# A graph network on one core: dense rows by coefficients, and a second pair of stage buffers

**Trace summary.** How to read it: one execution, slowest core, us unless ns; L and a number is a source line. 1 busy time by engine, 2 the same in 40 slices (tenths; PEclk the granted TensorE clock), 3 DMA queues, 4 the chain that set the end, 5 groups by cost and what they waited for, 6 DMA issues and landing times.

```text
span 3375.5 us, 45018 instructions
## 1 busy us (share of the span) xinstructions
PE 1880.4 (56%) x13086; PEld 1507.2 (45%) x13086; DVE 2379.4 (70%) x4849; ACT 940.6 (28%) x1914; POOL 1752.2 (52%) x1788
## 2 busy tenths in 40 slices
PE   7997677884888544535554555444344443514211
PEld 6776455554777444434443444333234343413211
DVE  7887888882555777788988989888798887212213
ACT  7775222220111222222322323222222222101000
POOL 7774366766677600043634335353443333777774
PEclk9998788886999555555555555555555555555555
DMA  2342344435332444333223233332323223212100
GB/s 61 76 99 66 95 109 107 105 97 178 81 82 71 104 141 131 115 130 106 76 89 109 85 105 93 100 94 70 100 80 98 74 68 92 73 46 67 31 24 10
DMA packets 258229, 298.67 MB, mean 88 GB/s; under 512 B 152882, under 2 KB 192164, under 8 KB 257958
## 3 DMA queue, kind: packets, MB, share of 16 engines
q1 hardware_dynamic: 164502, 187.61, 19.0%
q0 software_dynamic: 52416, 51.15, 7.8%
q10 hardware_dynamic: 41168, 58.36, 5.2%
HBM read 174.60 MB, written 126.49 MB: 89 GB/s over the span
## 4 chain that ended last, share of the span: by engine, by line
DVE 34%; PE 21%; issue 20%; POOL 13%; DMA 5%; ACT 4%; SPq 1%; DVEq 1%; POOLq 0%; ACTq 0%
POOL shared L677 8%; POOL out L681 5%; PE ps L1774 5%; DVE uns L1616 3%; PE ps L1783 3%; DVE same L1314 3%; PE ps L1790 3%; DVE late L1717 2%; DVE same L1192 2%; PE ps L1880 1%; DVE lns L1424 1%; PE ps L1914 1%; DMA shared<-d_zero 1%; DVE same L1198 1%; PE ps L1910 1%
## 5 line engine op out<-in xcount | busy, mean ns | idle before, releaser
L677 POOL DMA_INDIRECT shared<-d_table,pidx x560 | 624.3, 1115 | 320.6 <-issue 167.3
L1955 PE MATMUL ps<-shared,same_s 128*128 128x48 f32 (+1 forms) x1792 | 411.3, 416 | 264.1 <-ACT same_s L1074 264.1
L1955 PEld LDWEIGHTS ps<-shared,same_s 128*128 128x128 f32 x1792 | 391.6, 330 | 275.9 <-issue 268.3
L677 POOL DMA_INDIRECT shared<-in_node_table,idx x392 | 409.8, 1045 | 132.1 <-issue 118.5
L825 POOL COPY pidx<-ptr 128x14 int32 x48 | 16.4, 341 | 760.8 <-DVE shared L1467 397.8
L1945 PE MATMUL ps<-same,shared 128*48 (+3 forms) x1792 | 156.0, 220 | 448.8 <-DVE shared L1467 448.8
L1945 PEld LDWEIGHTS ps<-same,shared 128*48 128x48 f32 (+1 forms) x1792 | 150.9, 196 | 509.6 <-issue 509.6
L1783 PE MATMUL ps<-same 128*128 128x512 f16 (+1 forms) x1176 | 286.5, 408 | 75.4 <-DVE same L1304 44.7
L1040 ACT ACTIVATE late<-late 128x672 f32<-128x672 f32 x266 | 201.4, 761 | 450.2 <-DVE late L1611 225.0
L1774 PE MATMUL ps<-same 128*128 128x128 f16 x4116 | 247.3, 221 | 15.6 <-issue 9.1
L681 POOL DMA_INDIRECT d_sorted<-shared,idx x196 | 217.1, 1107 | 66.0 <-issue 51.7
(11 more groups left out here) (246 smaller groups left out, 3920.5 us busy)
## 6 DMA issues: line engine op xcount, KB each, us to landing
same<-d_hilo SPq DMA_DIRECT2D x112, 224.0 KB, 3.7
d_table<-late SPq DMA_DIRECT2D x60, 343.0 KB, 2.4
late<-in_x_dense ACTq DMA_DIRECT2D x28, 672.0 KB, 5.0
out<-late ACTq DMA_DIRECT2D x28, 672.0 KB
shared<-d_y SPq DMA_DIRECT2D x46, 336.0 KB
d_z<-late SPq DMA_DIRECT2D x46, 336.0 KB, 3.4
d_pref<-late SPq DMA_DIRECT2D x42, 343.0 KB
same<-d_src SPq DMA_DIRECT2D x28, 448.0 KB, 4.6
```

What stands on the lines that cost most here:

```text
L677: pool.indirect_dma_start(dst, None, table, bass.IndirectOffsetOnAxis(ap=index, axis=0), bounds_check=rows - 1, oob_is_err=False).then_inc ...
L1955: mm(dst, same_s[:, k * P:(k + 1) * P], msg_f[:, u, k * width:(k + 1) * width], start=(k % GR == 0), stop=False)
```

**Timings so far.**

| | before |
|---|---|
| median of 3 runs | 3374.88 us (3374.53 to 3379.52) |
| the profiled execution's own time | 3377.1 us |
| its span in the profile | 3375.5 us |
| VectorE (DVE) busy | 2379.4 us, 70% |
| TensorE (PE) busy | 1880.4 us, 56% |
| GpSimd (POOL) busy | 1752.2 us, 52% |
| ScalarE (ACT) busy | 940.6 us, 28% |
| chain that ended last | DVE 34%, PE 21%, issue 20%, POOL 13% |
| mean granted TensorE clock | 0.641 of full speed |

**Task.**

```python
x = _layernorm(x + power_iteration(x))            # 10 steps: h = 0.9 * segsum(norm * h[col]) + 0.1 * x
x = _layernorm(x + segsum(edge_weight * x[dst]) @ W1 + bias)
x = _layernorm(x + relu(segsum(norm2 * x[dst]) @ W2.T + b2))
x = _layernorm(x + layernorm3(x + segsum(gate * x[dst] * cw) / tot))  # with gamma and beta
```

**Patch.** The dense rows are no longer normalized four times over at full width. The mean and three dot products of each row come from small matmuls of a transposed copy of x, which is loaded beside it; the variances of the second, third and inner fourth normalization follow from these in columns of 2 x 14 numbers, and the result before the last normalization is put together as x times a factor plus a matmul of six coefficients per row with six basis rows. Only the first centring and squares and the last normalization stay at full width, in instructions over both units at once. A step's second gathering body and the side body get two stage buffers of their own (`stage_b`, laid over tiles that are dead by then, `mid`), with semaphores of their own; the indices of the first two bodies are copied once. Where a body goes through a weight, its sums are now copied from PSUM in two halves, since banks 2 and 3 now hold the dense products. The core of the diff follows; removed lines, set-up code, and the counting function `staged` are left out.

```diff
...
+        bd = early[0:CH * BASIS, 0:CH * F]
+        basis = early[:, CH * F:CH * F + BASIS * F].rearrange("p (k c) -> p k c", c=F)
+        dup = early[:, CH * F + BASIS * F:CH * F + (BASIS + 2 * DOTS) * F].rearrange("p (k v c) -> p k v c", k=DOTS, v=2)
+        at_c = CH * F + 2 * CH * BASIS
+        coefs = early[:, CH * F:at_c].rearrange("p (v t k) -> p v t k", v=2, t=CH)
+        coef_t = early[0:CH * BASIS, at_c:at_c + 2 * P].rearrange("p (v c) -> p v c", v=2)
+        us = early[:, at_c + 2 * P:at_c + 2 * P + 8 * 2 * CH].rearrange("p (k v t) -> p k v t", k=8, v=2)
+        dots_r = sb("dots_r", [2 * F, 2 * DOTS])
+        qc = sb("qc", [P, 8])
...
+        def dot(k):
+            return bank(2, 2 * CH * DOTS).rearrange("p (t v k) -> p k v t", v=2, k=DOTS)[:, k]
+        def rest_of():
+            return ps[:, 2 * 512:6 * 512].rearrange("p (b x) -> p b x", b=4)[:, :, 0:GR * F]
+        def alone(kind, j):
+            return kind not in (SIDE1, SIDE3) and isinstance(j, int) and j == 0
+        def stage_of(kind, j, u):
+            return stage[:, u] if kind == FIRST or alone(kind, j) else stage_b[:, u]
...
+        def landed(eng, kind, s, nb, j, u):
+            eng.wait_ge((s_st if kind == FIRST or alone(kind, j) else s_second)[u], staged(kind, s, nb, j))
...
+            def stage_load(kind, s, j, b):
+                if alone(kind, j):
+                    used = BODIES if kind == STEP and s == 0 else counted("body", *((step_kind(s - 1), s - 1) if kind <= LAST else
+                           (LAST, STEPS) if kind == LAYER1 else (kind - 1, 0)), nb, 0) + 1
+                elif isinstance(j, int) and j == 1:
+                    used = before("body", kind, s, nb)
+                else:
+                    used = counted("body", kind, s, nb, j)
+                for u in range(2):
+                    sp.wait_ge(s_msg[u], used)
+                    settled(sp)
+                    values = d_pref[VALUES[kind]][:, chunk_cols(b, u, FW)] if kind in VALUES else d_zero
+                    sp.dma_start(stage_of(kind, j, u).rearrange("p t c -> p (t c)"), values).then_inc((s_st if alone(kind, j) else s_second)[u], 16)
+            def body_out(kind, s, j, b, done=None):
                 m = counted("body", kind, s, nb, j)
                 begins = isinstance(j, int) and j == 0
...
                 for u in range(2):
                     sp.wait_ge(s_out[u], m)
                     settled(sp)
...
                         settled(sp)
                         sp.dma_start(gb[:, u].rearrange("p t c -> p (t c)"), d_gate[:, chunk_cols(b, u, F)]).then_inc(s_g[u], 16)
...
+            def pass_traffic(kind, s, done, coming, between=None):
+                stage_load(kind, s, 1, a0 + 1)
+                body_out(kind, s, 0, a0, done)
+                if coming is not None:
+                    stage_load(*coming, 0, a0)
+                if between is not None:
+                    between()
+                body_out(kind, s, 1, a0 + 1, (kind, s, a0 + 1, 1))
+                def more(j, b):
+                    stage_load(kind, s, j, b)
+                    body_out(kind, s, j, b, (kind, s, b, 1))
+                rest(sp, nb, a0, more)
...
             def pass_gathers(kind, s, j, b):
...
+                slot = 4
+                if isinstance(j, int):
+                    slot = 2 * j
+                for u in range(2):
+                    landed(pool, kind, s, nb, j, u)
+                settled(pool)
+                if slot == 4:
+                    indices(4, b, counted("more", kind, s, nb, j) + 3)
+                else:
+                    for u in range(2):
+                        pool.sem_inc(s_pidx[u], 1)
+                for u in range(2):
+                    done = (s_gat if slot == 0 else s_gat_b)[u]
                     for k in range(CH):
+                        into, at = stage_of(kind, j, u)[:, k, :], pidx[:, slot + u, k:k + 1]
                         if kind in (LAYER1, LAYER3):
...
+                            gather(into[:, 0:F], y_table[1 if kind == LAYER1 else 2], at, EPAD, done)
                         else:
...
+                            gather(into, d_table[3 if kind == LAYER2 else STEP_READS[half_of(s)]], at, EPAD, done)
...
                 if not (first and u == 0):
                     act.wait_ge(s_agg[1 - u], m + u)
                 settled(act)
                 if kind in THROUGH:
...
+                    act.wait_ge(s_half, counted("half", kind, s, nb, j) + (u + 1))
+                    nc.scalar.copy(aggt[:, 0:GC], ps[0:F, 0:GC]).then_inc(s_halfc, 1)
+                    act.wait_ge(s_tail[u], m + 1)
+                    nc.scalar.copy(aggt[:, GC:2 * GC], ps[0:F, 0:GC]).then_inc(s_aggt[u], 1)
...
+                def pair_square(l):
+                    act.wait_ge(s_ucen, cen_of_pair(q, l) + 1)
+                    nc.scalar.activation(usq, ut, ACT.Square).then_inc(s_usq, 1)
+                def pair_root(k, dst, src, eps):
+                    act.wait_ge(s_uvar, root_of_pair(q, k) + 1)
+                    nc.scalar.activation(dst, src, ACT.Sqrt, bias=eps, scale=1.0 / F).then_inc(s_usd, 1)
                 positions(kind, s, j, b, 0)
                 positions(kind, s, j, b, 1)
                 if kind not in THROUGH:
                     sums(kind, s, j, b, 0)
...
+                pair_square(0)
+                if q + 1 < UNITS // 2:
+                    load_pair(q + 1)
+                pair_root(0, coefs[:, :, :, 0], us[:, 0], eps_c[:, 2:3])
+                if kind in THROUGH:
+                    sums(kind, s, j, b, 0)
+                pair_root(1, us[:, 4], us[:, 2], qc[:, 3:4])
+                pair_root(2, us[:, 5], us[:, 3], qc[:, 4:5])
+                pair_root(3, us[:, 6], us[:, 2], eps_c[:, 0:1])
+                sums(kind, s, j, b, 1)
+                act.wait_ge(s_rest, q * 2 + 1)
+                nc.scalar.copy(coef_t.rearrange("p v c -> p (v c)"), bank(3, 2 * P, CH * BASIS)).then_inc(s_ctc, 1)
+                pair_square(1)
+                chunk_end(kind, s, j, 0)
+                pair_root(4, us[:, 4], us[:, 0], 0.0)
+                act.wait_ge(s_uo, q + (CHUNKS + 1))
+                act.dma_start(out_dense[:, q * (2 * CH * F):(q + 1) * (2 * CH * F)], udone.rearrange("p v t c -> p (v t c)")).then_inc(s_uow, 16)
...
                 part(message, 0)
...
+                dve.wait_ge(s_ux, before_pair(q) * 16 + 32)
+                dve.wait_ge(s_dots, q + 1)
+                dve.wait_ge(s_uo, q + CHUNKS)
+                v.tensor_tensor(ut, ux, dot(0).unsqueeze(3).broadcast_to([P, 2, CH, F]), ALU.add).then_inc(s_ucen, 1)
                 part(message, 1)
...
+                dve.wait_ge(s_usq, ln_of_pair(q, 0) + 1)
+                v.tensor_reduce(us[:, 0], usq, AX_X, ALU.add).then_inc(s_uvar, 1)
+                part(carry, 0)
+                rooted(0)
+                own_u.link(v.reciprocal(us[:, 1], s0))
+                own_u.link(v.tensor_tensor(us[:, 2], us[:, 0], us[:, 1], ALU.mult))
+                own_u.link(v.tensor_tensor(us[:, 2], us[:, 2], dot(1), ALU.add))
+                v.tensor_tensor(us[:, 2], us[:, 2], us[:, 1], ALU.mult).then_inc(s_uvar, 1)
+                own_u.link(v.tensor_tensor(us[:, 3], dot(2), us[:, 1], ALU.mult))
+                part(spread, 0)
+                rooted(1)
+                own_u.add(v.tensor_tensor(t01, s0, us[:, 4], ALU.mult))
+                own_u.link(v.reciprocal(us[:, 1], us[:, 4]))
+                own_u.link(v.scalar_tensor_tensor(us[:, 2], us[:, 2], qc[:, 0:1], us[:, 1], ALU.add, ALU.mult))
+                own_u.link(v.scalar_tensor_tensor(us[:, 3], us[:, 2], qc[:, 2:3], us[:, 3], ALU.add, ALU.add))
+                v.tensor_tensor(us[:, 3], us[:, 3], us[:, 1], ALU.mult).then_inc(s_uvar, 1)
+                rooted(2)
+                own_u.add(v.tensor_tensor(t012, t01, us[:, 5], ALU.mult))
+                own_u.link(v.reciprocal(us[:, 1], us[:, 5]))
+                own_u.link(v.scalar_tensor_tensor(us[:, 2], us[:, 3], qc[:, 1:2], us[:, 1], ALU.add, ALU.mult))
+                v.tensor_tensor(us[:, 2], us[:, 2], us[:, 1], ALU.mult).then_inc(s_uvar, 1)
+                own_u.link(v.scalar_tensor_tensor(us[:, 7], t012, float(F * EPS), t012, ALU.mult, ALU.mult))
+                part(finish, 0)
+                rooted(3)
+                own_u.link(v.reciprocal(us[:, 1], us[:, 6]))
+                own_u.add(v.tensor_tensor(coefs[:, :, :, 1], s0, us[:, 1], ALU.mult))
+                own_u.add(v.tensor_tensor(coefs[:, :, :, 3], t01, us[:, 1], ALU.mult))
+                own_u.sync()
+                v.tensor_tensor(coefs[:, :, :, 5], dot(3), us[:, 1], ALU.mult).then_inc(s_coef, 1)
+                own_u.link(v.tensor_tensor(flat(usq), rows48[:, 3:4, :].broadcast_to([P, 2 * CH, F]), per_node(us[:, 1]), ALU.mult))
+                own_u.link(v.scalar_tensor_tensor(flat(ut), flat(usq), 1.0, flat(ut), ALU.add, ALU.mult))
+                dve.wait_ge(s_rest, q * 2 + 2)
```

(124 more changed lines are left out.)

244 lines of the change are left out of this document (105 added, 139 removed).

**Effect.** New time over old: 0.9419, so faster.

| | before | after |
|---|---|---|
| median | 3376.21 us (4 runs) | 3178.02 us (4 runs, 3173.9 to 3188.79) |
| ratio | | 0.9419, 95% interval 0.9397 to 0.9442 |
| VectorE busy | 2379.4 us, 70% | 1979.7 us, 62% |
| TensorE busy | 1880.4 us, 56% | 2184.9 us, 69% |
| chain that ended last | DVE 34%, PE 21%, issue 20% | PE 45%, DVE 26%, issue 10% |

The kernel is 198 us faster. VectorE lost 400 us of work and TensorE gained 305 us; the chain that ended last went over from the one to the other. Where the gain lies can be read from the stores of the dense rows, three pairs to a step. The store of the first pair of dense rows is issued at 1507.53 us (1496.59 before) and that of the last at 2669.03 (2844.53 before), so the 27 pairs between take 1161.5 us in place of 1347.9. What follows the last store takes 503 us in place of 531.

The account below looks back on a forecast made before the run. The two gathers were to bound each step: 80 us plus 5, 2 and about 28 make 115 to 118, 27 less. Nine steps give 245 us, late side bodies 40, set-up costs 10: 275 less, 3,100 us (3,010 to 3,190).

Parts of the forecast that it names:

- the layers: The part outside the steps: forecast to stay as they are, with no gain.
- VectorE's work: Dense rows, per pair: about 34 full-width passes become 14, some 17 us less, small column operations giving back perhaps 2.
- The two gathers then bound the step: Steps: the second gather follows the first directly; 56 transfers with gaps make 80 us, the step 115 to 118.
- the landing: In a step, after the gathers' transfers: 2 us.
- the end of the body after its message: In a step: 34 us before, about 28 after, as roots and products hold up what VectorE saves.
- the way from the last sum to the next transfer: In a step: 8 us before the first transfer, rather 5 without the fill.
- four products of 0.8 us: End of a body: four more products of 0.8 us, with five square roots in turn, hold up VectorE's saving.
- a share of 40: Late steps: the heavier side bodies give some 40 us more gain, beyond 245 us from nine steps.
- set-up and split copies: Extra work of the change: forecast to cost 10 us.
- way to the other side: Roots, coefficients and products keep every pair at 51 us; three such bodies bound the step: 3,390 us; chance of slower 0.03.

**Why the prediction was right in its time and wrong in its bound.**

The prediction was 3,100 us (3,010 to 3,190); measured were 3178.02 us. The gain forecast was 275 us and the gain measured 198. That the time fell into the range is in part luck: the nine steps gained 186 us where 285 were forecast, and without the 28 us that the layers gained, which were forecast at nothing, the kernel would have taken 3,206 us.

**The main cause of the gain** is that two walls of a step were moved together, VectorE's work and the wait for the second gather. Either part alone gains less: the dense rows by coefficients with one pair of stage buffers took 3325.29 us, 50 less than before; the second buffers with the old dense rows took 3263.43 us, 112 less. Both together gain 198, 36 more than the sum. In the first four steps this is plainest: 143.0 us a step before, 142.7 with the coefficients alone, 132.1 with the buffers alone, 126.1 with both. With the coefficients alone VectorE waits 15 us for the second gather in a step; with the buffers alone VectorE is busy for 94% of the time. Each part uncovers the wall that the other one removes.

**VectorE's work**: forecast were some 15 us less in each of 28 pairs, 420 us; VectorE's busy time fell by 400. This term held.

**"The two gathers then bound the step"**: this is the step that failed. The prediction added up a chain of the gathers (80 us; measured 80.7), the landing (2), the end of the body after its message (28; 30) and the way from the last sum to the next transfer (5; 4.2), about 117 us in all, and made it the length of a step. Its terms were right, but a step took 126.4 us: the message came 12.2 us after the last transfer, where 2 were taken, and so some 10 us later than the gathers allowed. With half of the second body's transfers left out the kernel took 3184.23 us, the same. A bound that can be cut at no effect is none.

**The term left out: TensorE.** The prediction priced four products of 0.8 us as a delay of one body's end (they took 4.82 us), left out the dot products, and never summed TensorE's row for a body. The change adds to it 14 small products (6.1 us), two transposes (0.6) and four products (4.8), 11.6 us; a gathering body then takes 35.6 us, in which TensorE has no wait over a microsecond. With the dot products issued twice the kernel took 3279.85 us, 102 more; with the four products of the coefficients cut from 4.82 to 1.84 us it took 3113.4, 65 less of at most 84. TensorE's series sets the pace of the gathering bodies.

**But not TensorE alone.** With the dot products left out the kernel took 3165.84 us, only 12 less, where I had expected 108. Between two bodies half of their 6 us was free, since TensorE would else wait 2.3 us for VectorE's finish and message; in front of the first gathering body, where TensorE waits 11.4 us for VectorE in any case, all of it was. Of the 6 us a step that were left, two side effects took most back: in some steps part of the side body ran at a lower granted clock (0.50 for 0.92), and in the later steps VectorE waited 42 us in all for a gate from memory in place of 14. So a step is a ring of TensorE and VectorE, not one engine's list, and the side body, in which TensorE waits for 20 of 55 us, is not paced by TensorE.

**The sizes.** In the first four steps 16.8 us were gained (143.0 to 126.1, between the stores of the dense rows) where 27 were forecast; in the five later ones, whose side bodies are heavier, 24 (155.3 to 131.4) where 27 and a share of 40 were forecast, some 35. The part before the first such store became 11 us longer; set-up and split copies were forecast at 10. The layers were to stay as they are, and gained 28 us. Groups of the layers' stretch show part of it: before, 2830 to 3375 us,

```profile
L677 POOL DMA_INDIRECT shared<-d_y,pidx x93 | 104.2, 1120 | 47.0 <-issue 28.2 <-DMA shared<-d_pref 15.1 <-POOL pidx L825 3.7
L677 POOL DMA_INDIRECT shared<-d_table,pidx x56 | 59.0, 1054 | 20.6 <-issue 17.8 <-POOL pidx L825 2.8
```

and after, 2650 to 3172 us:

```profile
L754 POOL DMA_INDIRECT mid<-d_y,pidx x56 | 65.9, 1176 | 17.1 <-issue 17.1
...
L754 POOL DMA_INDIRECT shared<-d_y,pidx x41 | 43.1, 1052 | 13.3 <-issue 13.3
```

GpSimd's 15.1 us of waiting for fills and 6.5 for copied indices are gone there. With the second buffers alone this part, after the last store of dense rows, took 505.6 us, 25 less than before; with the coefficients alone 520, 11 less. Both kernels copy the indices once, so what the buffers give beyond that is not shown apart. The prediction's way to the other side, that the chain of square roots, coefficients and products keeps every pair as long as before (51 us), didn't come: a gathering body takes 35.6 us.

**Still open**: what sets the length of the side body, in the later steps above all; VectorE's wait for the gate is 14 us of all five, and no run takes that wait away. Nor was a kernel tried whose gathers and TensorE products were cut together, so the 117 us of the gathers as the next wall are an estimate, added up from the terms above.

**What to carry to other kernels.**

Where a change moves work from one engine to another, sum the receiving engine's row for one turn of the loop before taking the next wall from elsewhere: here VectorE gave up 14 us a body (400 us in 28 pairs), TensorE took on 11.6, and TensorE's 35.6 us became the pace of two bodies in three. Two walls of similar height have to be moved together, and the gain of each alone says little of the pair (50 and 112 us alone, 198 together). Doubling a cost and leaving it out are not the same experiment: doubled, the dot products cost 102 us, left out they gave back 12. Half of them or more stood in waits that were there anyway, and taking them out moved other things: a load came ahead of one that VectorE waits for. So read the periods of the steps too, and not only the kernel's time, before you call such a cost free.

**What the runs showed of the hardware.**

A product's price fell far less than its output columns: cut from 336 columns to 8, the four products of the coefficients took 1.84 us in place of 4.82, still 0.46 us each, and the 14 dot products with 8 columns took 6.14 us, 0.44 each. Each fp32 product appears in the trace as two multiplications and two loads of the stationary operand (784 of each for 28 x 14 dot products), and such a load takes 331 ns in the mean, though the loads overlap. The Trainium skill, "TensorE: Matmul & The Clock Gate", section on LDWEIGHTS, says that this load's time goes by the columns of the stationary operand and not by the contraction rows; the trace agrees: in the changed kernel a load of 84 rows took 337 ns in the median and one of 96 rows 333, both of 128 columns, and one of 128 rows and 48 columns took 193 in the mean. By that section's formula, columns over 1.2, 128 columns would take some 107 ns, an estimate; the fp32 loads of this trace took three times as long, and the measurement decides.

In the steps TensorE's granted clock was low where TensorE was busiest. In the two gathering bodies of the changed kernel it was 0.50 of full speed, the lower level of 1.2 GHz, with TensorE busy for 68 of 71 us (first line; time, then busy us of PE, PEld, DVE, ACT, POOL, granted clock, DMA share, GB/s). In the side bodies of the first four steps it rose for a while: it was 0.89 from 1866 to 1878 us, and the four products of the coefficients took 2.50 us there, not 4.82. With the dot products doubled TensorE was busy for 266 of 300 us at 0.53.

```profile
1772.00:1843.00 71.00, 67.91 (x321) 56.51 (x321) 43.54 (x81) 15.14 (x23) 19.53 (x19) 0.50 0.50 156
1866.00:1878.00 12.00, 9.40 (x55) 7.68 (x55) 8.90 (x16) 3.45 (x5) 9.56 (x9) 0.89 0.10 14
```

```profile
1869.09 2.50 PE L2124 MATMUL ps<-early 84*128 84x336 f32 x8 [1.00 <-ACT early L1231]
```

```profile
1700.00:2000.00 300.00, 265.94 (x1250) 229.76 (x1251) 169.06 (x300) 62.27 (x97) 124.90 (x112) 0.53 0.39 117
```

Nor does the number type of the products tell the two apart: the products that make the gates, from 800 to 1100 us, are fp32 too, and ran at 0.94 before and 0.95 after, with TensorE busy for 257 of 300 us. The clock fell at the start of the first pass (0.53 from 1100 to 1200 us, 0.50 from there to 1400, before), where TensorE was busy for 47 to 57 of 100 us. Why it rises and falls where it does is not shown by any run here.
